# Rows on two queues, keys ahead of wqk, and the last step in halves

### Which function is being tuned?

```python
def _L0_ffn_ref(x, expert_sel, keys, values):          # 16 experts, H = 128
    sel = sigmoid(einsum('bsd,ed->bse', x, expert_sel))
    scores = relu(einsum('bsd,edh->bseh', x, keys))
    return einsum('bseh,ehv,bse->bsv', scores, values, sel)
def _L0_attn_ref(x, W_q, W_k, W_v, W_g, W_o, log_decay):
    Q, K, V = x @ W_q.T, x @ W_k.T, x @ W_v.T          # in chunks of 32 rows
    O = ((Q K^T) * decay_mask) V
    return sigmoid(x @ W_g.T) * O @ W_o.T + x
def _L1_attn_ref(x, Wg, bg, Wv, bv, Wd, bd, gate_W):   # 4 linear scans, top 2 mixed
    x_scan = sigmoid(g) * tanh(v)
    a = 0.001 + 0.998 * sigmoid(d)
    h = _linear_scan(x_scan, a)                        # h_t = a_t h_(t-1) + x_t
    return einsum('bsm,mbsd->bsd', comb, h)
def _L1_ffn_ref(x, ...):                               # each row to 1 of 8 experts
    return relu(x @ w1[e] + b1[e]) @ w2[e] + b2[e]
x = x + _L0_attn_ref(xn) + _L0_ffn_ref(xn)             # xn = layernorm(x)
x = x + _L1_attn_ref(xn) + _L1_ffn_ref(xn)             # xn = layernorm(x)
```

### What does the change do?

The rows of group 0 are loaded in two halves on two queues. Among the weights, keys0 and wv are loaded first, wqk third. The four small loads move from the ScalarE queue behind the first weights. The slice of the keys that the first expert needs is split by itself, on VectorE between statistics and normalization; the rest is split behind the normalization. The product of W_q and W_k is formed behind the first keys product, in another bank. Eight matmuls on zeros stand ahead of the transposes, and the transposes follow the normalization tile by tile. In part B all gathers are issued at once behind the expert slots, the first-layer rows of groups 4 to 7 have buffers of their own, the additions stand at fixed steps of groups 4 to 6, VectorE mixes in all groups from 2 on, and the last step of the last group (matmuls, activations, scan, weighting, mixing, transposes) is done in halves of 256 columns; the two halves of its sum are stored from two queues.

```diff
+N_WARM = 8
...
-    for n in ("keys0", "v", "qk", "vals0", "g", "keys1", "vals1", "keys2", "vals2", "o", "keys3", "vals3"):
+    for n in ("keys0", "v", "vals0", "qk", "g", "keys1", "vals1", "keys2", "vals2", "o", "keys3", "vals3"):
...
-    wqk_ps = ps[:, 2, :].rearrange("p (c i) -> p c i", c=DC)
+    wqk_ps = ps[:, 5, :].rearrange("p (c i) -> p c i", c=DC)
...
-        return isinstance(g, int) and (2 <= g < B_FIRST or g == GROUPS - 1)
+        return isinstance(g, int) and g >= 2
...
-        FIRST_LOADS = ["qk", "keys0", "v", "vals0"]
+        FIRST_LOADS = ["keys0", "v", "qk", "vals0"]
...
-            sp.dma_start(x_in[:], x_v[0]).then_inc(x_ld, 16)
+            sp.dma_start(x_in[:, 0:2, :], x_v[0][:, 0:2, :]).then_inc(x_first, 16)
...
-            for name in FIRST_LOADS + order[len(FIRST_LOADS):n_a]:
+            for name in FIRST_LOADS:
+                weight(name)
+            sp.dma_start(gw_raw[:], cpo(a["gates"])).then_inc(small_in, 16)
+            sp.dma_start(scan_bias[:], a["scan_bias"]).then_inc(small_in, 16)
+            sp.dma_start(ebias[:], on_all(a["expert_bias"])).then_inc(small_in, 16)
+            sp.dma_start(gate_b[:], on_all(a["gate_b"])).then_inc(small_in, 16)
+            for name in order[len(FIRST_LOADS):n_a]:
...
+            act.dma_start(x_in[:, 2:4, :], x_v[0][:, 2:4, :]).then_inc(x_ld, 16)
             act.dma_start(decay[:, 1:2], on_all(a["log_decay"][0:1])).then_inc(dec_in, 16)
-            act.dma_start(gw_raw[:], cpo(a["gates"])).then_inc(small_in, 16)
-            act.dma_start(scan_bias[:], a["scan_bias"]).then_inc(small_in, 16)
-            act.dma_start(ebias[:], on_all(a["expert_bias"])).then_inc(small_in, 16)
-            act.dma_start(gate_b[:], on_all(a["gate_b"])).then_inc(small_in, 16)
...
+                raw = wqk_ps if name == "qk" else staged(name)
+                if name == "keys0":
+                    hi, raw = other_keys(hi), other_keys(raw)
+                act.activation(hi, raw, ACT.Copy).then_inc(w_hi, 1)
...
                     split("vals0")
+                    split("qk")
...
+            act.wait_ge(w_in[0], 16)
+            act.activation(expert0(keys_h), expert0(staged("keys0")), ACT.Copy).then_inc(k0_hi, 1)
             split("keys0")
+            split("v")
             for c in range(DC):
                 t_hi(act, c, xT_h[:, c, :], ps[:, 6 + c, :])
-            split("v")
-            split("qk")
-            act.wait_ge(small_in, 16 * 4)
-            act.activation(gw[:, :, 0, :], gw_raw[:], ACT.Copy).then_inc(gw_ready, 1)
...
+            dve.wait_ge(x_first, 16)
+            ln_stats(dve, x_in, stats0, bn0, range(0, 2))
             dve.wait_ge(x_ld, 16)
-            ln_stats(dve, x_in, stats0, bn0)
+            ln_stats(dve, x_in, stats0, bn0, range(2, 4))
             ln_aggr(dve, stats0, mv0, bn0, mvs0, 0)
+            dve.wait_ge(k0_hi, 1)
+            dve.tensor_tensor(expert0(keys_l), expert0(staged("keys0")), expert0(keys_h).bitcast(F32),
+                              ALU.subtract).then_inc(k0_lo, 1)
             ln_norm(dve, xn, x_in, mv0, rstd0, rs0, xn0, 0)
             split("keys0")
             for c in range(DC):
                 xT_lo(0, c)
             split("v")
-            split("qk")
...
                 up(0)
+                if first:
+                    pe.wait_ge(w_in[chunks["qk"][0] % N_STAGE], 16)
+                    for j in range(DC):
+                        for o in range(DC):
+                            last_mm = pe.matmul(wqk_ps[:, j, :], wqk_raw[:, 0, o, j * P:(j + 1) * P], wqk_raw[:, 1, o, :],
+                                                start=o == 0, stop=o == DC - 1)
+                    last_mm.then_inc(qk_full, 1)
                 values(0)
...
+                    if first and k == 1:
+                        weights("qk")
                     down(k)
...
-            pe.wait_ge(w_in[chunks["qk"][0] % N_STAGE], 16)
-            for j in range(DC):
-                for o in range(DC):
-                    last_mm = pe.matmul(wqk_ps[:, j, :], wqk_raw[:, 0, o, j * P:(j + 1) * P], wqk_raw[:, 1, o, :],
-                                        start=o == 0, stop=o == DC - 1)
-            last_mm.then_inc(qk_full, 1)
             pe.wait_ge(consts, 7)
-            pe.wait_ge(xn0, JT)
+            for _ in range(N_WARM):
+                pe.matmul(ps[:, 5, 0:D], ident[:], zeros[:], start=True, stop=True)
             for c in range(DC):
-                transposes(pe, xn, c).then_inc(side_full, 1)
+                for j in range(JT):
+                    if c == 0:
+                        pe.wait_ge(xn0, j + 1)
+                    last_mm = pe.transpose(side2[:, c, j * P:(j + 1) * P], xn[:, j, c * P:(c + 1) * P], ident[:])
+                last_mm.then_inc(side_full, 1)
             body(0, True, False)
...
+            def last_products():
+
+                g, i = GROUPS - 1, MC - 1
+                m, c = divmod(i, DC)
+                s = slice(c * P, (c + 1) * P)
+                for half in (0, 1):
+                    pe.wait_ge(act_g, 3 * (MC * g + i - 1 + half))
+                    t = slice(half * HALF, (half + 1) * HALF)
+                    for w in range(3):
+                        for k in range(DC):
+                            last_mm = mm3(pe, ps[:, 3 * (1 - half) + w, t], WB_h[m][w][:, k, s], WB_l[m][w][:, k, s],
+                                          x1T[:, ring(g), 0, k, t], x1T[:, ring(g), 1, k, t], k == 0, k == DC - 1)
+                        last_mm.then_inc(b_full, 1)
+
+            def last_rows():
+
+                g = GROUPS - 1
+                pe.wait_ge(fin_ok, g)
+                pe.wait_ge(acc_ok, 6 * g + 5)
+                for j in range(JT):
+                    pe.transpose(side4[:, j, 0:P], accT[:, 0, j * P:(j + 1) * P], ident[:])
+                for half in (0, 1):
+                    pe.wait_ge(acc_ok, 6 * g + 6 + half)
+                    for j in (2 * half, 2 * half + 1):
+                        last_mm = pe.transpose(side4[:, j, P:2 * P], accT[:, 1, j * P:(j + 1) * P], ident[:])
+                    last_mm.then_inc(fin_full, 1)
+
             def to_rows(g):
...
+            act.wait_ge(fin_ok, GROUPS + 1)
+            act.dma_start(out_v[GROUPS - 1][:, 2:4, :], late_sum(GROUPS - 1)[:, 2:4, :]).then_inc(out_st, 16)
...
-            gather(y_b, pos_i[:, (B_FIRST - 1) * JT:B_FIRST * JT], y_in)
-            for g in range(B_FIRST, GROUPS):
-                body(g)
+            for g in (3, 4, 0, 5, 6, 1, 2, 7):
+                index = pos_i[:, g * JT:(g + 1) * JT]
+                if g < B_FIRST - 1:
+                    gather(first_y[:, g], index, first_y_in[g])
+                else:
+                    gather(late_y[:, g - B_FIRST + 1], index, y_in[g - B_FIRST + 1])
...
+            def last_half(half):
+
+                g, i = GROUPS - 1, MC - 1
+                n, b = MC * g + i, i % 2
+                t = slice(half * HALF, (half + 1) * HALF)
+                dve.wait_ge(act_g, 3 * (n + half) + 2)
+                dve.tensor_tensor(xs_b[:, b, t], act_o[:, b, 0, t], act_o[:, b, 1, t], ALU.mult).then_inc(xs_ok, 1)
+                dve.wait_ge(a_ok, n + half + 1)
+                dve.wait_ge(xs_ok, n + half + 1)
+                if half == 0:
+                    dve.wait_ge(hst, n - MC + 1)
+                    carry = hstate[:, i:i + 1]
+                else:
+                    dve.wait_ge(scan_ok, n + 1)
+                    carry = h_b[:, b, HALF - 1:HALF]
+                dve.tensor_tensor_scan(h_b[:, b, t], a_b[:, b, t], xs_b[:, b, t], carry, ALU.mult,
+                                       ALU.add).then_inc(scan_ok, 1)
+                dve.wait_ge(scan_ok, n + half + 1)
+                dve.wait_ge(acc_ok, 6 * g + i - 3)
+                dve.tensor_tensor(hw_b[:, b, t].rearrange("p (t q) -> p t q", q=P),
+                                  h_b[:, b, t].rearrange("p (t q) -> p t q", q=P),
+                                  comb_b[:, ring(g), 2 * half:2 * half + 2, M - 1, :], ALU.mult).then_inc(hw_ok, 1)
+                dve.wait_ge(fin_full, g)
+                dve.wait_ge(hw_ok, n + half + 1)
+                dve.tensor_tensor(accT[:, DC - 1, t], accO[:, DC - 1, t], hw_b[:, b, t], ALU.add).then_inc(acc_ok, 1)
+
+            def add_y(g):
+
+                if g < B_FIRST - 1:
+                    dve.wait_ge(first_y_in[g], 64)
+                    dve.tensor_tensor(first_res[g], first_res[g], first_y[:, g], ALU.add).then_inc(first_ok, 1)
+                    return
+                if g >= B_FIRST:
+                    dve.wait_ge(late_x_in[g - B_FIRST], 16)
+                dve.wait_ge(y_in[g - B_FIRST + 1], 64)
+                dve.tensor_tensor(late_sum(g), late_sum(g), late_y[:, g - B_FIRST + 1], ALU.add).then_inc(fin_sum, 1)
+
+            LATE_ADDS = {(4, 3): [3], (4, 6): [4], (5, 4): [0], (5, 5): [5], (5, 7): [6], (6, 4): [1], (6, 5): [2],
+                         (6, 7): [7]}
+
             def step(g, i):
 
...
```

(105 more changed lines are left out.)

16 lines of the change are left out of this document (7 added, 9 removed).

### Where does the old version spend its time?

How to read it: one execution, slowest core, us unless ns; L and a number is a source line. 1 busy time by engine, 2 the same in 40 slices (tenths; PEclk the granted TensorE clock), 3 DMA queues, 4 the chain that set the end, 5 groups by cost and what they waited for, 6 DMA issues and landing times. The chain is left out here.

```text
span 1054.6 us, 19932 instructions
## 1 busy us (share of the span) xinstructions
PE 1029.5 (98%) x6564; PEld 920.0 (87%) x6564; DVE 753.7 (71%) x1264; ACT 626.4 (59%) x1138; POOL 366.9 (35%) x305
## 2 busy tenths in 40 slices
PE   6999999999999999999999999999999999999996
PEld 5898898989889898898877888899999999888885
DVE  4875756656575576767769879877777677488788
ACT  4553544444444454545565656788888888566664
POOL 2444453444444344343453783000000000264441
PEclk9999999999999999999999999999999999999998
DMA  5207111010111201513156266578877876332314
GB/s 162 91 17 239 41 40 60 0 64 35 40 60 40 85 15 40 181 61 140 41 202 259 93 214 243 199 241 264 273 264 249 276 249 210 126 125 100 116 58 139
DMA packets 74847, 141.07 MB, mean 134 GB/s; under 512 B 9904, under 2 KB 42544, under 8 KB 73776
## 3 DMA queue, kind: packets, MB, share of 16 engines
q1 hardware_dynamic: 65872, 126.94, 35.1%
q0 software_dynamic: 3072, 8.39, 2.4%
q10 hardware_dynamic: 5856, 5.15, 1.5%
HBM read 101.86 MB, written 38.60 MB: 133 GB/s over the span
## 5 line engine op out<-in xcount | busy, mean ns | idle before, releaser
L734 POOL TENSOR_TENSOR acc<-acc,ytmp 128x512 f32<-128x512 f32 x120 | 156.4, 1303 | 245.9 <-ACT ytmp L823 227.3
L1439 ACT ACTIVATE act_o<-ps,scan_bias 128x512 f32<-128x512 f32 x192 | 130.1, 688 | 106.5 <-PE ps L380 90.9
L823 ACT ACTIVATE ytmp<-ps,sel 128x256 f32<-128x256 f32 x256 | 107.6, 472 | 100.4 <-PE ps L1041 99.8
L889 DVE SCALAR_TENSOR_TENSOR hT_l<-ps,hT_h 128x512 fp32r<-128x512 f32 x128 | 87.7, 685 | 104.1 <-ACT hT_h L786 103.9
L1039 PE MATMUL ps<-vals_h,hT_h 128*128 128x256 f32 x512 | 145.2, 284 | 0.8 <-DVE hT_l L889 0.7
L1040 PE MATMUL ps<-vals_l,hT_h 128*128 128x256 f32 x512 | 143.6, 280 | 0.0
L1041 PE MATMUL ps<-vals_h,hT_l 128*128 128x256 f32 x512 | 143.5, 280 | 0.0
L786 ACT ACTIVATE hT_h<-ps 128x512 fp32r<-128x512 f32 x128 | 76.5, 598 | 96.1 <-PE ps L380 95.9
L1580 POOL DMA_INDIRECT y_b<-y_d,pos_i x20 | 25.6, 1280 | 290.0 <-DMA y_d<-y_sb 267.1
L925 DVE SCALAR_TENSOR_TENSOR acc<-ps,sel,acc 128x256 f32<-128x256 f32 x240 | 104.0, 474 | 3.0 <-PE ps L1041 2.9
L1703 DVE TENSOR_TENSOR_SCAN h_b<-a_b,hstate,xs_b 128x512 f32<-128x512 f32 x64 | 90.0, 1406 | 22.2 <-ACT a_b L1444 16.9
(11 more groups left out here) (224 smaller groups left out, 2766.4 us busy)
## 6 DMA issues: line engine op xcount, KB each, us to landing
raw<-w SPq DMA_DIRECT2D x78, 512.0 KB, 5.1
x1T<-xT_d SPq DMA_DIRECT2D x16, 512.0 KB, 4.9
comb_b<-comb_d SPq DMA_DIRECT2D x8, 1024.0 KB, 8.5
w_small<-w SPq DMA_DIRECT2D x14, 512.0 KB, 4.5
xs_d<-zeros ACTq DMA_DIRECT2D x1, 4992.0 KB, 19.6
x_in<-x SPq DMA_DIRECT2D x8, 512.0 KB, 4.0
x_d<-x SPq DMA_DIRECT2D x8, 512.0 KB, 4.5
xn_d<-xn SPq DMA_DIRECT2D x8, 512.0 KB, 2.6
```

The costliest lines, as they stand in the source:

```text
L734: pool.tensor_tensor(dst[:, 2:4, :], acc[:, 2:4, :], ytmp[:, k % 2, :, :], ALU.add).then_inc(acc23, 1)
L823: act.activation(ytmp[:, k % 2, j - 2, :], yb(k, j), ACT.Copy, scale=sel[:, j, k:k + 1]).then_inc(y_23, 1)
L1439: act.activation(act_o[:, i % 2, w, :], ps[:, 3 * (i % 2) + w, :], func, bias=scan_bias[:, w, i:i + 1]).then_inc(act_g, 1)
```

### How fast was the old version?

| what | number |
|---|---|
| median of 3 runs | 1055.35 us |
| the profiled execution's own time | 1056.41 us |
| its span | 1054.6 us |
| matrix engine (PE) busy | 1029.5 us, 98% |
| VectorE (DVE) busy | 753.7 us, 71% |
| ScalarE (ACT) busy | 626.4 us, 59% |
| GpSimd (POOL) busy | 366.9 us, 35% |
| PE busy from 0 to 10 us | 0.98 us |
| PE busy from 1045 to 1055 us, and its granted clock there | 1.74 us, 0.70 |
| first statistics of the rows begin | 7.28 us |
| PE's longest waits in all: for the load of wqk; for the last mixing (two waits) | 9.0 us; 4.5 us |

### What was expected?

The matrix engine, busy for 98% of the span, was taken to set the time. About 1.2 us lost at the beginning and 2.1 gained at the end made about 1 us less: likeliest 1054.1 us, range 1052.2 to 1056.2.

### What happened to the run time?

About level: a run takes 0.19% less time than it did.

With the change the kernel takes 1053.83 us (median of 12 runs, 1052.27 to 1055.84); the kernel before, run beside it, takes 1055.45 us (12 runs, 1053.69 to 1058.79). The ratio is 0.9981, with a 95% interval of 0.9972 to 0.9990: 1.1 to 3.0 us less. The profiled execution has a span of 1053.0 us instead of 1054.6.

The account below looks back on a forecast made before the run.

Parts of the forecast that it names:

- a loss of 1.2 us at the beginning: Before the matrix engine's first products: 1.5 us gained, 1.75 and 0.9 us lost, in sum about 1.2 us lost.
- The end, 2.1 us gained: VectorE's tail: late adds moved to earlier groups, half chains and half sums; sums end near 1049.7 instead of 1051.84 us.
- The mixing of the step before the last: Tail on VectorE: without the late adds of gathered rows, this mixing ends at about 1044.2 us instead of 1045.71.
- the two half chains: Tail on VectorE: two chains of 256 columns follow the mixing and take some 4.1 us with gaps.
- More mixing on VectorE, no stall: Late groups: mixing moved from GpSimd makes some 32 us of VectorE work in a group of 33.6, so no stall.
- The rows and the transposes, 1.5 us gained: Beginning: first keys product starts at about 13.7 us instead of 15.16, from tile-by-tile transposes (1.1) and two queues (0.4).
- Two queues for the rows: Beginning, load of the rows: two queues may save another 0.4 us.
- the transposes that follow tile by tile: Beginning: four transposes of the first half of the columns follow the normalization tile by tile, saving about 1.1 us.
- The product of wqk, 1.75 us: Beginning, matrix engine: the product, now behind the first keys product, costs about 1.75 us at full rate.
- a slow first keys product, 0.9 us: Beginning, matrix engine: part of the first keys product runs at half rate, costing another 0.9 us.
- the warm matmuls end five idle microseconds too early: Beginning, matrix engine: added warm matmuls end near 6 us, about five idle microseconds too early to hold the rate.
- That the product costs its time because it now comes behind the keys: Beginning: behind the first keys product nothing hides the wqk product, which before filled time without normalized rows; about 1.75 us.

### Why was the prediction right, and where its steps were not?

The main cause of the measured outcome is the shorter tail on VectorE. From the end of the last scan product to the end of the span it was 10.6 us before and is 8.4 us with the change; with the end of the change alone the kernel took 1053.56 us, 0.9975 of the kernel before, and with the beginning alone 1056.81 us, 1.0015 of it. The full change lies between, at 1053.83 us and 0.9981 (0.9972 to 0.9990). The forecast was 1054.1 us, from a loss of 1.2 us at the beginning and a gain of 2.1 at the end; the traces of the two kernels show 0.6 and 2.2. The end was forecast by its mechanism. That the beginning came out near the forecast is in part luck: the rows and transposes gained 1.2 us more than assumed, and the first two products cost 0.4 more, with 0.2 behind them.

- **The end, 2.1 us gained: held, in size and mechanism.** The sums end 2.3 us closer behind the start of the last scan matmul (5.8 instead of 8.1 us), and the store behind them took 2.76 us as before. The mixing of the step before the last, which I had put 1.5 us earlier without the late additions, ended 0.1 us behind the last scan product instead of 1.7; the two half chains took 4.4 us (1044.61 to 1049.03) where I had 4.1. With the last step put back in one piece, the tail was 9.8 us. So 0.8 us of the 2.2 came from the additions of gathered rows that left the last group, and 1.4 from the halves (a scan of 0.75 us and products of 0.42 behind the last product instead of 1.28 and 0.69) together with a better clock: the last transposes had a granted clock of 1.00 in the full change and of 0.50 in the other, and two traces with the halves and 0.50 had tails of 8.6 and 8.7 us, so 0.2 of the 1.4 is the clock.
- **More mixing on VectorE, no stall: held.** From 910 to 1040 us the matrix engine was busy without a gap in both traces (130.00 of 130 us), though GpSimd's mixing of groups 4 to 6 had moved to VectorE. VectorE was busy for 108.3 of these 130 us, 28 in the 33.6 us of a group, where I had 32.
- **The rows and the transposes, 1.5 us gained: mis-sized.** Two queues for the rows were priced at 0.4 us, but the rows were there 3.3 us earlier (4.00 instead of 7.28). I had read the 7.28 us as the time that the bytes need; from 2 to 4 us the DMA engines moved 111 GB/s before and 309 after. Only 1.56 us of this reached the normalization (9.24 instead of 10.80), which waited for the load and the split of the first keys. From the start of the normalization to the first eviction it took 1.80 instead of 2.90 us, the 1.1 us that I had given to the transposes that follow tile by tile. But in the trace of the end alone, which has the old code here and whose transposes took 1.04 us instead of 1.92, it took 2.44 us. So the new order is worth 0.6 us, and the other 0.5 comes from the rate of the matrix engine: right in sum by luck. Together the first keys product started 2.65 us earlier instead of 1.5. With the first expert's keys split on VectorE behind the normalization, the normalization started at 7.49 us and the keys product at 12.12 instead of 12.51: the wait for the keys is mostly hidden by the other splits of the same load. The Trainium skill, DMA: Bandwidth & Descriptors, section "Issuing engines are not separate DMA queues", says that all issuing engines feed the same 16 DMA engines and that several of them save only issue time. By that rule the second queue is not what brought 3.3 us, and the four small loads that left the ScalarE queue in the same change are the other candidate; no run here separates the two.
- **The product of wqk, 1.75 us, and a slow first keys product, 0.9 us, because the warm matmuls end five idle microseconds too early: held in kind, with another course.** In the trace of the full change the product took 2.2 us and the keys product 0.8 us more than before, while the granted clock was 0.50 from 13 to 16 us. The 1.75 us does not follow from its rows: half of the 3.78 us that I started from is 1.9, and the 16 matmuls that I set beside it took 1.95; at full clock the product measured 1.5. The warm matmuls ended at 7.8 us and not near 6, and the engine idled 1.9 us behind them. The transposes still ran at full rate (the last five within 0.6 us), and the clock fell only behind them. Whether the idle time ahead of the transposes brings the fall is not shown: the clock stayed up in one trace each with 0.1 and 1.2 us of it, but also with 2.5 us, where the wqk product came ahead of the transposes. With the clock at 1.00 throughout, as in the trace of the beginning alone, keys and wqk product took 1.5 us each and the wqk projection started at 24.88 us, 0.8 earlier than before instead of 0.6 later.
- **That the product costs its time because it now comes behind the keys: not its place.** With it put back ahead of the transposes and wqk loaded second, it held them up, the first keys product started at 14.37 us and the wqk projection at 24.86, the same as with the product behind the keys and the clock up. The kernel took 1053.86 us, as the full change did (ratio 0.9977 against 0.9981). The product cost nothing before because the rows came late, and in these traces it costs its time in either place once they come early.
- **What stays open.** Traces with the clock's fall have the wqk projection 1.4 us later (26.31 against 24.88), and twelve warm matmuls instead of eight kept it up in their trace. The median did not move with them (1054.1 us, ratio 0.9985), so how often it falls is not known. The twelve runs of the full change fall in two by their mean granted clock: the five fastest (1052.27 to 1053.44 us) have 0.997 to 0.999, the other seven (from 1053.69 on) 0.994 to 0.996. But the mean does not say where the clock was down, as there is a second place, in code that the change leaves alone: near 674 to 678 us, in the expert slots behind a wait for VectorE's split of the expert rows (1.9 to 2.7 us, in all eight traces), it was down to 0.50 for 3 to 4 us in five of the eight, among them that of the kernel before and that of the full change. The beginning alone cost 0.5 to 2.7 us by the timing, and by the traces anything from 0.8 us gained to 1.2 lost, as the kernel before too had its projection at 25.72 in one trace and at 25.11 in another. The middle of the kernel (from the wqk projection to the first late scan product) took from 879.2 to 880.9 us in the eight traces, so a single span can't settle a question of 1 us.

The Trainium skill, TensorE: Matmul & The Clock Gate, Part 1, says that the throttled clock is the default, that activity releases it, and that the point of the change differs from run to run. The traces agree in that the same eight warm matmuls, issued at 2.19 us in each, took 5.54 to 6.50 us in five traces.

### What carries over to other kernels?

Where one engine is full from start to end, look at the two stretches in which it is not, and take from the tail what is not bound to its data: here additions whose operands were long there (0.8 us), and then cut the last step in halves (1.2 us, and 0.2 that the clock gave). With the additions gone and the step whole, VectorE waited 0.78 us for ScalarE: only then did the length of one step show. At the beginning, follow an earlier load to the first product behind the whole stretch and not to the next instruction; a lead of 3.3 us at the load was 1.6 at the normalization, 2.65 at the first product and a loss of 0.6 at the projection. Work moved out of an idle time has to be paid for somewhere, and as the traces here show (granted clock 0.50 from 13 to 16 us in two with the new beginning, 1.00 in a third), the first products may run at half clock in one execution and not in the next.

### What did the runs show of the hardware that was not expected?

- The granted clock of the first microseconds does not tell the rate. In the kernel before it reads 1.00 from the start, yet the eight transposes of group 0 took 1.92 us, as against 1.04 us in the trace with the end alone, where the same instructions stand at the same place behind the same wqk product, and the granted clock reads 1.00 as well.
- At the beginning the clock fell not in the idle time but during dense work behind it. The engine idled 1.92 us ahead of the transposes and 1.07 ahead of the first keys product, and the fall to 0.50 came at about 12.9 us, when the keys product was running, for more than 3 us. In the run with the keys split behind the normalization, 2.43 us of idle time ended at 12.12 and the fall came between 13 and 14 us. The end differs: there it fell while the engine idled, between 1050 and 1051 us in the full change, behind transposes that ended at 1049.52.
- A matmul of 256 float32 columns is recorded as two instructions: the source has four in the wqk product and eight warm ones, the traces show 8 and 16. I had counted eight matmuls in the wqk product; its price was taken from the recorded instructions and was not touched by that.
